# Eight buffers instead of four for the rows of the routed tiles

**Profile.** How to read it: one execution, slowest core, us unless ns; L and a number is a source line. 1 busy time by engine, 2 the same in 40 slices (tenths; PEclk the granted TensorE clock), 3 DMA queues, 4 the chain that set the end, 5 groups by cost and what they waited for, 6 DMA issues and landing times. The chain is left out here.

```text
span 7877.2 us, 103657 instructions
## 1 busy us (share of the span) xinstructions
PE 6252.4 (79%) x35500; PEld 3454.2 (44%) x35500; DVE 4250.5 (54%) x8502; ACT 3273.6 (42%) x7854; POOL 1056.6 (13%) x1131
## 2 busy tenths in 40 slices
PE   5889898885466644989899889787787898988887
PEld 3334343332233323445444555433332455556754
DVE  8768786657010112656567323398897544543641
ACT  2556565400111111445445311398898523542121
POOL 4222221022311133000000000211010000001110
PEclk8999998987677767999999899899998777998898
DMA  3323231210344433222221011322221100012100
GB/s 108 93 76 85 75 86 53 96 38 25 119 136 132 135 120 112 83 69 80 72 68 52 29 35 37 110 88 86 83 81 61 37 0 6 0 35 94 48 25 23
DMA packets 281192, 549.50 MB, mean 70 GB/s; under 512 B 29726, under 2 KB 186789, under 8 KB 261909
## 3 DMA queue, kind: packets, MB, share of 16 engines
q1 hardware_dynamic: 262388, 493.46, 20.8%
q0 software_dynamic: 18336, 50.09, 1.7%
HBM read 414.73 MB, written 128.75 MB: 69 GB/s over the span
## 5 line engine op out<-in xcount | busy, mean ns | idle before, releaser
L2411 DVE TENSOR_REDUCE t<-banks 128x1 f32<-128x512 f32 x2048 | 1372.7, 690 | 374.3 <-PE banks L2294 307.7
L2499 ACT ACTIVATE t<-banks 128x1024 f32<-128x1024 f32 x1024 | 1044.2, 1025 | 784.0 <-PE banks L2323 779.2
L2737 ACT ACTIVATE t<-banks,t 128x256 f32<-128x256 f32 x2048 | 939.8, 536 | 66.3 <-DVE t L2674 44.0
L2294 PE MATMUL banks<-t 96*128 96x512 bf16 x2048 | 800.1, 396 | 206.3 <-PEq L66 89.8
L2674 DVE TENSOR_REDUCE t<-banks 128x4 f32<-128x1024 f32 x512 | 622.9, 1217 | 89.2 <-PE banks L2620 50.0
L2340 PE MATMUL banks<-t 128*17 128x256 f32 x8192 | 642.4, 385 | 20.8 <-ACT t L2499 17.6
L2323 PE MATMUL banks<-t 97*128 97x256 bf16 x4096 | 650.4, 273 | 0.0
L2737 ACT ACTIVATION_READ_ACCUMULATOR t<-banks,t 128x1 f32 x2048 | 520.8, 268 | 0.0
L2323 PEld LDWEIGHTS banks<-t 97*128 97x128 bf16 x4096 | 390.3, 98 | 256.5 <-issue 111.8
L1196 DVE TENSOR_TENSOR t<-banks,t 128x192 f32<-128x192 f32 x127 | 45.4, 357 | 842.7 <-ACT t L1177 842.7
L2294 PEld LDWEIGHTS banks<-t 96*128 96x128 bf16 x2048 | 198.9, 97 | 658.3 <-DVE t L2411 336.2
(11 more groups left out here) (424 smaller groups left out, 10499.3 us busy)
## 6 DMA issues: line engine op xcount, KB each, us to landing
t<-in_L_ffn_w SPq DMA_DIRECT2D x127, 640.0 KB, 4.1
scratch_k<-t SPq DMA_DIRECT2D x192, 384.0 KB, 14.4
t<-scratch_k SPq DMA_DIRECT2D x192, 384.0 KB
t<-in_ctxT SPq DMA_DIRECT2D x128, 512.0 KB, 15.4
t<-scratch_k SPq DMA_DIRECT2D x192, 256.0 KB
t<-scratch_k SPq DMA_DIRECT2D x192, 128.0 KB
t<-in_L_ffn_w SPq DMA_DIRECT2D x18, 1024.0 KB
t<-in_c_rope_k SPq DMA_DIRECT2D x32, 512.0 KB, 16.5
```

What stands on the lines that cost most here:

```text
L2294: mm = nc.tensor.matmul(ps[:, 4 + g % 2, :], qstack[0:SHIFT, h, t * P:(t + 1) * P], kstack[0:SHIFT, h % 3, kc * KC:(kc + 1) * KC], start=T ...
L2411: nc.vector.tensor_reduce(gm[:, h % 2, g // NK, g % NK:g % NK + 1], ps[:, 4 + g % 2, :], AX.X, ALU.max).then_inc(max_done, 1)
L2499: nc.scalar.activation(p[:, i % 3, :].rearrange("p (b t) -> p b t", b=2), ps[:, 2 * (i % 2):2 * (i % 2) + 2, :], ACT.Exp).then_inc(exp_don ...
L2737: nc.scalar.activation(p[:, i % SL, j * T:(j + 1) * T], ps[:, 2 * (i % 3) + j // 2, (j % 2) * T:(j % 2 + 1) * T], ACT.Exp, bias=nm[:, i % ...
```

**Starting point.**

- median of 3 runs: 7866.71 us (7864.13 to 7872.68)
- profiled execution: 7878.97 us, of which the span from first to last instruction is 7877.2 us
- mean granted TensorE clock over the span: 0.873
- busy share of the span: PE 79%, DVE 54%, ACT 42%, POOL 13%
- stretch of the routed loop: 2030 to 2897 us from the span's start

**Task.**

```
x = x + _L0_ffn_ref(_layernorm(x), gate_w, w_gate, w_up, w_down)

scores = softmax(x @ gate_w.T)                      # 1024 tokens x 64 experts
topk_w, topk_ids = top_k(scores, 8)
topk_w = topk_w / (topk_w.sum(-1) + 1e-20)
sort_idx = argsort(topk_ids.reshape(-1))            # 8192 (token, expert) pairs by expert
sorted_tokens = x[sort_idx // 8]
g = ragged_dot(sorted_tokens, w_gate^T, group_sizes)    # 256 -> 192
u = ragged_dot(sorted_tokens, w_up^T, group_sizes)
out = ragged_dot(silu(g) * u, w_down^T, group_sizes)    # 192 -> 256
y = sum over a token's 8 pairs of out * topk_w
```

**Patch.** XS is 8 instead of 4. With it the tile `rows` has eight slots of 256 float32 a partition (4 KB more a partition; the tiles that are allocated behind it lie 4 KB further on), and there are eight semaphores `rows_a` to `rows_h` in place of four. All else is as it was: weights keep four buffers, y three.

```
-    XS, WS, YS, GS = 4, 4, 3, 8
+    XS, WS, YS, GS = 8, 4, 3, 8
...
-            rows_in, w_in, kept = (rows_a, rows_b, rows_c, rows_d), (w_a, w_b, w_c, w_d), (kept_a, kept_b, kept_c)
+            rows_in = (rows_a, rows_b, rows_c, rows_d, rows_e, rows_f, rows_g, rows_h)
+            w_in, kept = (w_a, w_b, w_c, w_d), (kept_a, kept_b, kept_c)
```

More of the change, by code:

```diff
@@ L1049, in _ @@
                 nc.vector.tensor_copy(table[:, :], ps[0:1, 2, 0:P])
-        names = ["placed", "rows_a", "rows_b", "rows_c", "rows_d", "w_a", "w_b", "w_c", "w_d", "turned", "rows_copied",
+        names = ["placed", "rows_a", "rows_b", "rows_c", "rows_d", "rows_e", "rows_f", "rows_g",
+                 "rows_h", "w_a", "w_b", "w_c", "w_d", "turned", "rows_copied",
                  "up_ready", "silu_done", "h_ready", "h_turned", "h_copied", "down_ready", "y_ready", "kept_a", "kept_b",
@@ L1055, in routed_experts @@
         with phase(core, *names) as (
-                block, placed, rows_a, rows_b, rows_c, rows_d, w_a, w_b, w_c, w_d, turned, rows_copied, up_ready,
+                block, placed, rows_a, rows_b, rows_c, rows_d, rows_e, rows_f, rows_g, rows_h, w_a, w_b, w_c, w_d, turned, rows_copied, up_ready,
                 silu_done, h_ready, h_turned, h_copied, down_ready, y_ready, kept_a, kept_b, kept_c, share_done, got_a,
                 got_b, got_c, got_d, got_e, got_f, got_g, got_h, added):
-            rows_in, w_in, kept = (rows_a, rows_b, rows_c, rows_d), (w_a, w_b, w_c, w_d), (kept_a, kept_b, kept_c)
+            rows_in = (rows_a, rows_b, rows_c, rows_d, rows_e, rows_f, rows_g, rows_h)
+            w_in, kept = (w_a, w_b, w_c, w_d), (kept_a, kept_b, kept_c)
             got_in = (got_a, got_b, got_c, got_d, got_e, got_f, got_g, got_h)
```

**After the run.** Change in run time: -5.1%.

The changed kernel takes 7467.6 us in the median (7459.89 to 7475.55, four runs), the kernel before 7866.1 (7864.13 to 7872.68, four runs): a ratio of 0.9492, 95% interval 0.9476 to 0.9509. The forecast was 7471, in a range of 7445 to 7575. The profiled execution took 7475.55 us with a span of 7473.7, against 7878.97 and 7877.2: 403.5 us less span.

What follows compares the result with a forecast made beforehand. The prediction took the routed loop to be bound by row loads issued late in POOL's order. 123 tiles at 3.64 us, 447.7 us in place of 843.55, 396 less: 7483 profiled, 12.3 lower in the median, 7471 us; range 7445 to 7575.

Steps and rivals of the forecast that it cites:

- The ring over POOL's order: Routed loop: rows land, turn, down, copy of y, store, next load issued behind it, landing; 6.86 us a tile.
- The size of the wait: Transposes of rows in the loop: 405.4 us of PE idle for scratch_placed, to fall to about nothing.
- 3.56 us a tile: Routed loop without the row wait: ring over TensorE, ACT and DVE at full clock, read from the loop's end.
- The clock: TensorE's granted clock in the new loop: 0.97 instead of 0.72, giving 3.64 us a tile, 396 us less.
- The lower neighbour: Lower clock bound, from a window with PE 84% busy: clock 0.92, 3.78 us a tile, 7488 us.
- Its working: PE's busy share behind the clock estimate: 0.44 + 1.03 + 1.46 + 0.38 = 3.31 of 3.56 us, 93%.
- the floor of the range: Four matmul groups of a tile alone, 3.31 us (7430), if the DVE chain overlapped better; range starts at 7445.
- Mixed clock: Rival: TensorE's clock in the loop stays at 0.72, 4.48 us a tile, 7574 us; chance 0.13.
- Weights late: Rival: up waits for weights if queueing doubles their landing to 8.2 us; 4.1 us a tile, 7528; chance 0.10.
- POOL as the bound: Rival: POOL's two DMA issues a tile bind from 1.8 us an issue; 6.2 us by the skill, about 7785; chance 0.02.
- One transfer after another: Slower rival: POOL's queue serves transfers serially, 7.7 us a tile, 104 us more, 7970; chance 0.02.

Runs made afterwards that it cites:

- the order alone: Kernel before with four row buffers kept, POOL's row loads two tiles further ahead (LEAD = 6): 7459.82 us, 0.9475 of before.
- the buffers alone: Changed kernel with eight row buffers, but POOL's load order as in the kernel before: 7870.74 us, 0.9996 of before.
- the fastest version: Changed kernel with turn_h ahead of up, DVE's copy ahead of its product, and five weight buffers instead of four: 7340.13 us, 0.9328 of before.

**Why the prediction was right.**

- **The ring over POOL's order: right.** It is shown from both sides, by the order alone (0.9475) and the buffers alone (0.9996). The buffers matter only because the code writes the order with XS.
- **The size of the wait: misread.** The earlier trace rows does not show 405.4 us of waiting in the loop, as the prediction says, but 313.8; the rest is the wait before the first tile, which the change leaves as it was. The sum did not use this number, so the forecast did not suffer, but the sign that it should fall to about nothing could not come: 91.6 us stay, none of them in the loop.
- **3.56 us a tile, read from one tile of the drain (the end of the loop): right**, 437.93 / 123 = 3.56. It was enough to look for a place where the old loop didn't wait for a load, and to check that the one thing that was missing there, `turn`, fits into a gap.
- **The clock: right in direction, too low by 0.03.** I took 0.97, the rows show 1.00. That term was mis-sized by 10 us: 3.64 us a tile and 396 us less, where 3.56 and 405.6 were measured. The lower neighbour, 0.92, was not of the same kind: in its stage 51.9 + 39.7 of the 167.52 us of PE are bf16 matmuls, while the loop has float32 alone. That 7471 lies so near to 7467.6 is partly luck: the rest of the program came out 2.1 us longer, and the median lay 8.0 us under the profiled execution where I had taken 12.3.
- **Its working was wrong in one step.** I had PE busy for 3.31 of 3.56 us, 93%, by adding the durations of four groups of matmuls. They overlap: in the fastest version the same groups go by in 2.59 us, and in the changed kernel the recorded share is 80%, below the 84% that I had used as the worse neighbour. The clock was at 1.00 all the same. The 3.31 us (7430) as the floor of the range was no floor: 7340 was reached with the same matmuls.
- **Mixed clock: did not come**, the clock was 1.00. That the loop's matmuls fill 96 or 128 rows and columns, which the prediction held against this rival, is not tested: no run changes their shapes. The Trainium skill's sentence on which the rival leaned (Perfetto Trace Analysis, section "Identifying the Most-Contended Engine": the busy share of matmuls doesn't measure how near TensorE is to its limit) is borne out here by another number. At the same clock of 1.00 the 80% of the changed kernel would leave 20% to gain, and 27% was gained (2.59 us a tile instead of 3.56).
- **Weights late: not at 3.56 us**, though the landing grew from 4.1 to 5.6. The mechanism was right and its place is the next step: `up` waits for weights with four buffers once a tile takes 2.90 us, and in the changed kernel with three.
- **POOL as the bound: no.** Its issues stayed at 536 to 585 ns beside a busier DVE. The lockout that SBUF — State Buffer of the Trainium skill describes, section "SBUF: two separate sides", did not show in this loop in any of the runs; DVE's two operations here read from PSUM. Ahead of the loop there is something like it: of the 12 scatters that POOL issued while DVE worked from SBUF to SBUF (1945 to 1962 us in the kernel before), 8 took 1.01 to 1.33 us, and the 52 after it 0.96 each. That is 0.4 us more at most; that DVE is the reason is likely but no run separates it.
- **One transfer after another: no.** A load and a store land in 5.1 us each, and one of each goes by every 3.56 us.

**What to carry to other kernels.**

In this loop, how far ahead a load ran was set by what stood before it on the queue that issued it, not by how many buffers it had: look for the wait in front of the issue, and count in turns of the loop from that wait to the use. Where a wait is to be removed, look in the old trace for one tile that didn't have it (at the start or in the drain), and read the new period there. Durations of neighbouring matmul groups overlapped here (a sum of 3.31 us in a tile of 2.59), so the spacing of their starts gives TensorE's pace, and their sum doesn't. And before a row is read as the wait of a loop, check that its stretch holds nothing but the loop.

**What the runs showed of the hardware that was not expected.**

- A DMA share of 0.81 left room: the same 896 KB a tile went from 255 GB/s at 0.81 to 314 at 0.93 and 353 at 0.97, while the weights' median landing stayed at 5.6 to 5.8 us.
- The clock stood at 1.00 with PE recorded as busy for 80% of the loop, and at 0.98 with three weight buffers at 76%; in the kernel before it was 0.72 at 63%, and in the last stage of the earlier trace rows 0.71 at 94%. The busy share doesn't order these.
- A row load of 128 KB landed in 3.7 us with the ring, 4.1 with one tile more of lead and 5.1 in the changed kernel: the landing times read from the loops that wait were too short for the one that doesn't.
